# Four-stage convolution sequence: 97 matmuls on zeros inside the graph stage's layers

### What does this kernel compute?

```python
def _gat(x, w_qkv, a_w, src, dst):
    ...
    q, k, v = jnp.split(qkv, 3, axis=-1)
    z = jax.nn.softplus(q[:, :, src] + k[:, :, dst])
    s = jnp.einsum('bteha,a->bteh', z, a_w[0])
    s = jnp.exp(s - s.max(axis=2, keepdims=True))
    sigma = jnp.full((Bx, Tx, J, H), 1e-10, x.dtype).at[:, :, src].add(s)
    attn = s / sigma[:, :, src]
    v1, v2 = jnp.split(v, 2, axis=-1)
    msg = attn[..., None] * v2[:, :, dst]
    agg = jnp.zeros((Bx, Tx, J, H, dh), x.dtype).at[:, :, src].add(msg)
    return x + ((1.0 - BETA) * v1 + BETA * agg).reshape(Bx, Tx, J, Cx)
...
for w, a, g, b, e in layers:
    xc = _ln(_gat(xc, w, a, e[0], e[1]), g, b)
...
x = _L0_conv_ref(x, ...)   # non-local attention
x = _L1_conv_ref(x, ...)   # triangle attention
x = _L2_conv_ref(x, ...)   # four graph layers
x = _L3_conv_ref(x, ...)   # Fourier block
```

### What does the change do?

A `zeros` tile (128 x 512, bf16), cleared in the first stage, is kept for the whole program; before, the same tile lived in the first stage alone. The helper `idle_columns` multiplies it by itself into one PSUM bank, and nothing reads the results. Calls of it stand at eight places in TensorE's program of the graph stage, in banks that no other engine reads then; four of these places also have a wait ahead of them. By the counts, layers 0 and 2 get 28 such matmuls each, layer 1 gets 23 and layer 3 gets 18, which makes 97.

```diff
+def idle_columns(pe, ps, bank, zeros, count):
+
+    for _ in range(count):
+        pe.matmul(ps[:, bank, :], zeros[:, 0:P], zeros[:, :], start=True, stop=True)
...
+            def idle(bank, count):
+
+                idle_columns(pe, ps, bank, zeros, count)
+
...
             def front(l, k):
                 if k == 0:
                     gather(l, 0, 0)
+                    wait(cent, (l - 1) * STREAMS + 1)
+                    idle(Z_BANKS[0], 5)
                 if l == 0 and k == 0:
                     shifts()
                 for d in range(ND[l]):
                     if d + 1 < ND[l]:
                         gather(l, k, d + 1)
                     queries_keys(l, k, d)
+                    if ND[l] == 2 and d == 1:
+                        idle(GATHER_BANK, 6)
                     if d < NT_:
                         turn(l, k, d)
                     if k and early_turn(l) and d == ND[l] - 2:
+                        wait(s_sub, before(NS, l, 1))
+                        idle(SCORE_BANK, 3)
                         turn_scores(l, 0)
...
                 if k == 0:
                     gather(l, 1, 0)
+                    if ND[l] > 2:
+                        wait(z_done, before(ND, l, 0) + ND[l] - 1)
+                        idle(Z_BANKS[0], 5)
                 else:
                     if not early_turn(l):
+                        idle(GATHER_BANK, 4)
                         turn_scores(l, 0)
                     sigma(l, 0)
+                    idle(GATHER_BANK, 5 if early_turn(l) else 2)
                     spread_sigma(l, 0)
                 scores(l, k, NS[l] - 1)
...
                 own(l, 1)
                 for g in range(2):
                     sums(l, 1, g)
+                if l + 1 < L:
+                    wait(cent, l * STREAMS + 1)
+                    idle(Z_BANKS[0], 5)
```

More of the change, by code:

```diff
@@ L58, in load_rows, with nonlocal_stage @@
     queue.dma_start(dst[ROW + W:2 * ROW, NT - 1:NT, :], pixel(0, 0, ROW - W, 1)).then_inc(rest, 16)
-def nonlocal_stage(nc, signals, x, w_both, w_g, w_out, identity, ident, tokens, later):
+def nonlocal_stage(nc, signals, x, w_both, w_g, w_out, identity, ident, tokens, warm, later):
     D = w_both.shape[2]
@@ L147, in nonlocal_stage @@
         probs, added, ones = sb("probs", [P, PROBS, NQ]), sb("added", [P, 2, NQ]), sb("ones", [P, 2, D])
-        warm = sb("warm", [P, 512], BF16)
         y, ysum = sb("y", [P, 2, PER * 2, ROW]), sb("ysum", [P, 2, PER * 2, ROW])
@@ L1191, in triangle_constants, with graph_stage @@
     return k, load, clear, make
-def graph_stage(nc, signals, nodes, tokens, ident, k_):
+def graph_stage(nc, signals, nodes, tokens, ident, zeros, k_):
     L = 4
@@ L2094, in conv_sequence @@
         gat, gat_later = graph_constants(nc, ctx, signals, a, ident[:, :])
+        zeros = ctx.enter_context(nc.sbuf_tensor("zeros", [P, 512], BF16))
         fft, fft_later = fourier_constants(nc, ctx, signals, a)
@@ L2107, in later @@
             return each(loads), each(clears), each(makes)
-        nonlocal_stage(nc, signals, a["x"], a["nonlocal_w_both"], a["nonlocal_w_g"], a["nonlocal_w_out"], a["identity"], ident, rows, later)
+        nonlocal_stage(nc, signals, a["x"], a["nonlocal_w_both"], a["nonlocal_w_g"], a["nonlocal_w_out"], a["identity"], ident, rows, zeros, later)
         triangle_stage(nc, signals, rows, nodes[:, :], {**tri, "ident": ident})
-        graph_stage(nc, signals, nodes[:, :], rows, ident, gat)
+        graph_stage(nc, signals, nodes[:, :], rows, ident, zeros, gat)
         fourier_stage(nc, signals, tokens, ident, fft, out)
```

### Where does the old version spend its time?

The page is one execution under the profiler, slowest core; times in us unless marked ns, Lnnn a source line. Parts: engine busy times, 40 slices in busy tenths (PEclk is TensorE's granted clock), DMA queues, the critical chain, the costliest instruction groups (busy, mean ns, idle before and its releaser), DMA issues. The chain is left out here.

```text
span 807.0 us, 16549 instructions; the slowest of 8 cores (802.4 to 807.0 us)
## 1 busy us (share of the span) xinstructions
PE 646.8 (80%) x7036; PEld 377.2 (47%) x7037; DVE 492.2 (61%) x739; ACT 336.8 (42%) x666; POOL 255.7 (32%) x178
## 2 busy tenths in 40 slices
PE   8999999999988887999774745967775877695484
PEld 4533433333337566766632533533443544365462
DVE  3836666766386677899948453465373375365525
ACT  3235444444545348566412415246315126512123
POOL 5066676577662003899820010020020020000200
PEclk9969999999997899999996958889887789899667
DMA  3300000000000000000000000000000000000001
GB/s 72 72 1 2 1 1 2 1 1 2 1 1 1 2 2 2 2 3 3 3 2 0 1 1 1 1 1 1 1 1 1 1 1 1 1 1 1 2 1 41
DMA packets 13620, 4.73 MB, mean 6 GB/s; under 512 B 11693, under 2 KB 13549, under 8 KB 13549
## 3 DMA queue, kind: packets, MB, share of 16 engines
q1 hardware_dynamic: 12973, 3.41, 1.9%
q10 hardware_dynamic: 576, 0.28, 0.2%
HBM read 2.89 MB, written 0.80 MB: 5 GB/s over the span
## 5 line engine op out<-in xcount | busy, mean ns | idle before, releaser
L404 DVE TENSOR_REDUCE nl_part<-nl_banks 112x1 f32<-112x448 f32 x196 | 111.6, 618 | 66.4 <-PE nl_banks L213 65.5
L470 POOL TENSOR_TENSOR nl_added<-nl_added,nl_probs 128x448 f32<-128x448 f32 x112 | 127.2, 1136 | 46.0 <-DVE nl_nmax_cols L418 26.0
L375 ACT ACTIVATE nl_probs<-nl_banks 128x448 f32<-128x448 f32 (+1 forms) x175 | 85.7, 541 | 90.8 <-PE nl_banks L265 90.8
L213 PE MATMUL nl_banks<-nl_phi,nl_theta 32*112 32x448 f32 x392 | 115.4, 590 | 1.7 <-DVE nl_part L404 1.7
L256 PE MATMUL nl_banks<-nl_theta,nl_phi 32*128 32x448 f32 x350 | 92.9, 589 | 0.0
L981 POOL TENSOR_TENSOR nodes<-tri_area,tri_v2s 128x1792 f32<-128x1792 f32 x20 | 79.9, 4032 | 15.5 <-ACT tri_area L819 8.9
L981 DVE TENSOR_TENSOR tri_area<-tri_area,tri_banks 128x1792 f32<-128x1792 f32 x36 | 71.1, 2013 | 3.8 <-ACT tri_banks L885 2.1
L1594 POOL TENSOR_TENSOR gat_sq<-tokens 128x896 f32<-128x896 f32 x3 | 5.0, 1680 | 164.1 <-DVE tokens L1687 164.1
L1349 PE MATMUL gat_banks<-gat_gather,nodes 64*64 64x49 f32 (+1 forms) x896 | 29.8, 288 | 27.6 <-PEq L528 14.1
L213 PEld LDWEIGHTS nl_banks<-nl_phi,nl_theta 32*112 32x112 f32 x392 | 37.3, 174 | 25.6 <-DVE nl_part L404 18.5
L256 PEld LDWEIGHTS nl_banks<-nl_theta,nl_phi 32*128 32x128 f32 x350 | 30.9, 190 | 37.8 <-ACT nl_probs L375 30.2
(11 more groups left out here) (251 smaller groups left out, 1173.5 us busy)
## 6 DMA issues: line engine op xcount, KB each, us to landing
out_dram<-fft_Y SPq DMA_DIRECT2D x8, 98.0 KB
gat_wvp<-in_graph_wvp_dram SPq DMA_DIRECT2D x2, 192.0 KB
nl_x_in<-in_x_dram SPq DMA_DIRECT2D x1, 320.0 KB
nl_x_in<-in_x_dram SPq DMA_DIRECT2D x1, 304.0 KB
nl_x_in<-in_x_dram SPq DMA_DIRECT2D x2, 128.0 KB, 4.6
gat_wqk<-in_graph_wqk_dram SPq DMA_DIRECT2D x1, 256.0 KB
fft_tab<-in_dft_dram SPq DMA_DIRECT2D x1, 146.0 KB, 2.1
nl_w_both<-in_nonlocal_w_both_dram ACTq DMA_DIRECT2D x1, 128.0 KB, 4.2
```

Source lines behind the costliest of these rows:

```text
L213: mm = pe.matmul(bank[0:TT, 0:NQ], projected[THETA][r:r + D, q:q + TT], projected[PHI][r:r + D, kc * NQ:(kc + 1) * NQ], start=True, stop=True)
L375: act.activation(probs[0:KT[m], i % PROBS, :], ps[0:KT[m], S_BANKS[i % 4], 0:NQ], ACT.Exp).then_inc(probs_ready, 1)
L404: dve.tensor_reduce(part[:, t, kc:kc + 1], ps[0:TT, BANK[n], 0:NQ], AX.X, ALU.max).then_inc(dve_out, 1)
L470: pool.tensor_tensor(to, probs[:, tile_of(c, 0) % PROBS, :] if m == 1 else to, probs[:, tile_of(c, m) % PROBS, :], ALU.add).then_inc(adds_ ...
```

### How long did it take before?

| | us | share of the span |
|---|---|---|
| profiled execution, its own time | 809.56 | |
| its span on the profiled core (core 6) | 807.0 | |
| TensorE matmul busy | 646.8 | 80% |
| VectorE busy | 492.2 | 61% |
| ScalarE busy | 336.8 | 42% |
| GpSimd busy | 255.7 | 32% |

### Did it help?

Change in run time: -2.4%.

| | before | after |
|---|---|---|
| time, median of 4 runs each, us | 809.4 | 788.97 |
| profiled core's span, us | 807.0 (core 6) | 785.9 (core 3) |
| mean granted clock, over the eight cores | 0.885 to 0.895 | 0.917 to 0.937 |
| four graph layers, median of the eight cores, us | 246.6 | 224.9 |

The ratio of after to before is 0.9762 (95% interval 0.9737 to 0.9787). The last row of the table is taken from the timelines: from the first gathering of layer 0 to the end of the last sums of layer 3.

What follows compares the result with a forecast made beforehand. The graph stage was taken as bound by a chain through three engines, with slow TensorE work on it; 12.5 us recovered less 2.3 us added, partly repaid, gave about minus 11 us: 798 us, 790 to 806 in 8 of 10 cases.

Steps and rivals of the forecast that it cites:

- The layers are bound by a chain through three engines, and slow matmuls lie on it: Graph stage: no engine is full; each layer chains TensorE, ScalarE and VectorE, and ScalarE waits for slow query and key products.
- The added matmuls fit into the waits: Graph stage: a group of 5 takes about 1.3 us, most waits 2.0 to 2.9 us, so most groups end in time.
- The slow clock's whole price: Four graph layers: some 25 us, about 7 at three layer boundaries, 3 in layer 0, 4 to 7 in each other layer.
- Half of that price comes back: Four graph layers: 12.5 us recovered, as some waits stay empty and ScalarE and VectorE meet part of the gain.
- The first group, in no wait: Behind the gathering, followed at once by other work: adds 2.3 us at the lower level, partly repaid by an earlier rise.
- The two mis-sized terms: Graph stage: 12.5 us recovered from the slow clock, and 2.3 us added by the first group, partly repaid.
- The way to a slower time: Graph stage: 21 short groups at 0.47 us a matmul delay awaited work 0.3 us on average; about 815 us; slower 0.07.

### Why was the prediction right in direction and too small in size?

The main cause: TensorE's granted clock in the four graph layers rose from 0.84 to 0.96 (profiled cores), because the added matmuls kept it working in its waits, and the layers became 21.7 us shorter (246.6 to 224.9 us, median of the cores). That accounts for the kernel's gain of 20.4 us (19.3 us by the ratio of the runs). With the same 97 matmuls cut to one column each, the layers took 245.5 us at a clock of 0.84 and the time was that of before (1.0011 of it).

Point by point:

- **The layers are bound by a chain through three engines, and slow matmuls lie on it.** Right. ScalarE's waits for its three main TensorE results fell by 22.7 us (109.0 to 86.3 us), while its own work in the layers stayed at 98.5 to 98.7 us.
- **The added matmuls fit into the waits.** Right for nearly all. A group of 5 took 1.25 us, against 1.3 predicted, and after most groups TensorE still waited 0.6 to 1.6 us for its signal, so they delayed nothing there.
- **The slow clock's whole price is about 25 us.** Supported but not measured as a total: the layers became 21.2 us shorter on the profiled cores (4.0, 5.3, 6.4 and 5.5 us). TensorE's own work in them fell by about 26 us (181.5 us busy before; 180.7 us after, with 25.7 us of added matmuls in it), and some of it is still slow, so with the work off the chain the price was above 25 us.
- **Half of that price comes back, 12.5 us.** This step failed: 21.2 us came back, some 85% of the estimated 25 us. The prediction let ScalarE and VectorE and the waits left empty take half. But ScalarE's and VectorE's work in the layers stayed as long as it was (98.5 to 98.7 us and 121.5 to 120.7 us), and TensorE's shorter work still reached the layers' length. The empty waits cost far less than allowed for: two waits of 2.72 us, in layers 1 and 3, have no group, and the turning, products and scores behind them took 4.0 and 4.2 us on the profiled core, 1.4 to 1.5 us more than fast rows of the same forms (0.62, 1.05 and 1.01 us). Part of what is left stands in layer 2 behind waits that are filled: the spreading of the sums (L1345) and the scores (L1384) took 0.98 and 1.85 us, against 0.58 and 1.01 us in layer 0. From the timeline of the kernel after, with its line numbers, layers 1, 2 and 3:

```profile
557.03 0.62 PE L1330 MATMUL gat_banks<-ident,gat_se 128*120 128x128 f32 x4 [2.72 <-ACT gat_sT L1536]
557.49 1.58 PE L1372 MATMUL gat_banks<-gat_xg,gat_wqk 128*128 128x240 f32 x4
559.00 1.83 PE L1384 MATMUL gat_banks<-gat_z,gat_ablk 128*32 128x480 f32 x8
...
611.89 0.98 PE L1345 MATMUL gat_banks<-gat_rs,gat_gather 128*49 128x112 f32 x4
612.80 1.85 PE L1384 MATMUL gat_banks<-gat_z,gat_ablk 128*32 128x490 f32 x8
...
670.58 1.08 PE L1330 MATMUL gat_banks<-ident,gat_se 128*120 128x128 f32 x4 [2.72 <-ACT gat_sT L1536]
671.45 1.81 PE L1372 MATMUL gat_banks<-gat_xg,gat_wqk 128*128 128x240 f32 x4
673.19 1.28 PE L1384 MATMUL gat_banks<-gat_z,gat_ablk 128*32 128x480 f32 x8
```

- **The first group, in no wait, adds 2.3 us.** This step failed too, in sign: the prediction named the earlier rise, but only as a partial repayment. The group itself cost 2.06 us on the profiled core, but the work behind it ran at the higher level so much earlier that the stretch from the first gathering to the first turning became shorter: 8.1 us on most cores before, 7.2 to 7.6 us after. Without the groups at the layer boundaries, this one among them, and with all groups inside the layers kept, it was 8.1 us again on most cores; with 2 matmuls in the group it was 8.4 to 8.8 us, the cost without the return.
- **The time.** 798 us was predicted, within 790 to 806; 788.97 us was measured, 1 us below the range; the ratio of the runs (0.9762) gives 790.1 us, at its lower edge. The two mis-sized terms explain the distance from 798 us: the layers gave back 21.2 us in all, about 0.5 us of it by the first group, where the prediction had 12.5 us less up to 2.3 us for that group.
- **The way to a slower time** (groups too short to hold the clock, paid at the lower level) did not come about: even with every group halved the kernel was 5.3 us faster than before, against 19.3 us with the whole change.

What stays open is why the clock still fell in layer 2 behind filled waits, and how far boundary and inner groups depend on each other. Alone the two kinds shortened the layers by 7.5 and 12.9 us, together by 21.7; cores of one run differ by up to 5.6 us in these partial kernels, so a dependence of 1 to 2 us is not settled.

### What carries over to other kernels?

Where equal matmuls of one kernel come in two lengths, subtract the fast from the slow ones along the chain: that sum estimates what a held clock can return, and here 21.2 us came back of an estimated 25. Fill every recurrent wait of TensorE with columns of real length that end before the signal (with one column in place of 512 the time was 1.0011 of that of before), and fill it well: with 42 of the 97 matmuls the median core's layers gained 47% of the whole, but the time, which follows the slowest core, only 27%. At the start of a stage such a group can pay even where nothing waits: here five matmuls gained about 0.5 us, while two cost 0.3 to 0.7 us.

### What did the runs show of the hardware that was not expected?

- No wait of TensorE inside the layers before was longer than 2.93 us on any core, and still the granted clock over them was 0.84 (profiled core).
- Matmuls on zeros held the clock up (0.96 over the layers with 512 columns in each); the same instructions with their weight loads but one column did not (0.84, five of them in 0.28 us).
- The layers' length took few distinct values from core to core, although all ran the same program: with the groups at the boundaries alone about 236.3 us on three cores and 239.1 to 239.9 us on five; with the whole change 224.0 to 224.9 us on all. The time is that of the slowest core, so the half-held clock of the halved groups showed less in it (27% of the whole gain) than in the median of the cores (47%).
